# Set-up, first preparation and first body as one section with an order of its own

**Profile.** The page is one execution under the profiler, slowest core; times in us unless marked ns, Lnnn a source line. Parts: engine busy times, 40 slices in busy tenths (PEclk is TensorE's granted clock), DMA queues, the critical chain, the costliest instruction groups (busy, mean ns, idle before and its releaser), DMA issues.

```text
span 921.9 us, 16110 instructions
## 1 busy us (share of the span) xinstructions
PE 845.1 (92%) x5128; PEld 523.8 (57%) x5128; DVE 647.4 (70%) x2312; ACT 645.3 (70%) x1416; POOL 346.9 (38%) x284
## 2 busy tenths in 40 slices
PE   6788999999999999999999999999599799999994
PEld 3546575765757667575665757656454344444442
DVE  2688889898998989889898898989653322222221
ACT  3766888888888889889898898887652233333331
POOL 2321454444544444453445534444043222222222
PEclk9999999999999999999999999999799999999998
DMA  9648062451633426244161440427523535454540
GB/s 330 238 158 243 24 185 78 129 168 52 195 86 122 144 69 202 66 143 120 66 184 49 136 116 24 127 56 268 215 59 69 127 61 88 87 86 78 92 73 0
DMA packets 56082, 110.98 MB, mean 120 GB/s; under 512 B 6576, under 2 KB 8240, under 8 KB 55360
## 3 DMA queue, kind: packets, MB, share of 16 engines
q1 hardware_dynamic: 47680, 92.84, 33.3%
q0 software_dynamic: 8176, 16.85, 9.6%
q10 hardware_dynamic: 144, 0.26, 0.1%
HBM read 47.22 MB, written 64.55 MB: 121 GB/s over the span
## 4 chain that ended last, share of the span: by engine, by line
PE 65%; DVE 15%; ACT 8%; DMA 4%; POOL 4%; issue 3%; SPq 1%; DVEq 0%; ACTq 0%; POOLq 0%
PE bank L119 16%; PE bank L976 12%; PE bank L125 10%; PE bank L997 6%; POOL t_small L2524 3%; PE bank L501 2%; PE bank L669 2%; ACT t_arena L2149 2%; DVE t_small L1310 2%; PE bank L569 2%; PE bank L538 1%; PE bank L562 1%; DMA t_arena<-xs_scratch 1%; PE bank L512 1%; PE bank L631 1%
## 5 line engine op out<-in xcount | busy, mean ns | idle before, releaser
L119 PEld LDWEIGHTS bank<-t_arena 128*128 128x128 bf16 (+1 forms) x1536 | 123.1, 123 | 114.3 <-issue 32.3
L119 PE MATMUL bank<-t_arena 128*128 128x128 bf16 (+1 forms) x1536 | 157.0, 238 | 16.9 <-ACT t_arena L2159 6.6
L976 PE MATMUL bank<-t_arena 128*128 x248 | 111.9, 594 | 2.4 <-ACT t_arena L2468 2.4
L125 PEld LDWEIGHTS bank<-t_ident,t_arena 128*128 128x128 f32 x618 | 71.9, 141 | 63.8 <-issue 39.2
L125 PE MATMUL bank<-t_ident,t_arena 128*128 128x128 f32 x618 | 98.4, 279 | 8.9 <-DVE t_arena L1095 1.9
L2650 POOL DMA_INDIRECT out_x<-t_arena,t_tokx x31 | 48.0, 1548 | 138.2 <-DVE t_small L1945 128.2
L2459 ACT ACTIVATE t_arena<-bank 128x256 f32<-128x256 f32 x31 | 11.9, 383 | 96.4 <-PE bank L976 96.4
L1948 DVE TENSOR_TENSOR t_arena<-t_arena,bank 128x256 f32<-128x256 f32 x31 | 13.0, 421 | 94.3 <-ACT t_arena L2459 94.3
L976 PEld LDWEIGHTS bank<-t_arena 128*128 128x128 f32 x248 | 44.6, 190 | 47.3 <-issue 47.3
L2532 POOL TENSOR_TENSOR t_small<-t_small,t_half 128x8 f32<-128x8 f32 x15 | 26.2, 1749 | 113.0 <-DVE t_small L1310 113.0
L997 PE MATMUL bank<-t_arena 128*128 x124 | 58.4, 594 | 0.5 <-ACT t_arena L2454 0.5
(11 more groups left out here) (815 smaller groups left out, 2241.2 us busy)
## 6 DMA issues: line engine op xcount, KB each, us to landing
xs_scratch<-t_arena SPq DMA_DIRECT2D x16, 2064.0 KB, 11.8
t_arena<-xs_scratch SPq DMA_DIRECT2D x39, 258.0 KB, 2.8
t_arena<-in_gate_up SPq DMA_DIRECT2D x32, 256.0 KB, 3.8
wm_scratch<-t_arena SPq DMA_DIRECT2D x30, 256.0 KB
t_arena<-wm_scratch SPq DMA_DIRECT2D x5, 1536.0 KB, 10.9
t_arena<-in_wmod SPq DMA_DIRECT2D x5, 1024.0 KB, 10.4
t_arena<-in_down SPq DMA_DIRECT2D x16, 256.0 KB, 3.1
out_x<-t_arena SPq DMA_DIRECT2D x16, 256.0 KB, 2.0
```

What stands on the lines that cost most here:

```text
L119: mm = pe.matmul(bank[:, s], lhs[:, s], rhs[:, s], start=True, stop=True)
L125: mm = pe.transpose(bank[:, 128 * k:128 * k + 128], src[:, 128 * k:128 * k + 128], idn)
L976: mm = pe.matmul(AA(u)[:, :], xT[u % 2][:, 128 * k:128 * k + 128], w_e[:, bass.ds(which[u], 1), 512 * k:512 * k + 512], start=(k == 0), st ...
```

**Timings so far.**

| | us |
|---|---|
| median of 3 runs | 925.0 |
| lowest, highest | 924.95, 927.04 |
| profiled execution, its own time | 923.61 |
| its span | 921.9 |
| TensorE busy | 845.1 (92%) |
| VectorE busy | 647.4 (70%) |
| ScalarE busy | 645.3 (70%) |
| GpSimd busy | 346.9 (38%) |

**Reference program.**

```python
mod = silu(c) @ wmod                       # six rows of 512: sa, ca, ga, sb, cb, gb
h = layernorm(x) * (1 + ca) + sa
q, k, v = split(silu(h @ W_qkv))           # 4 heads of 128
q = q / (norm(q) + 1e-5); k = k / (norm(k) + 1e-5)
lr0, lr1, lr2 = softplus(h @ W_lr + b_lr + base)
# for each chunk, in order:
gate, hb, dhidden = k @ w0, k @ w2, v @ w1.T
w1 += ns5((silu(gate) * hb * lr1).T @ v)
w0 += ns5((k * lr0).T @ dgate_before_act)
w2 += ns5((k * lr2).T @ (dhidden * silu(gate)))
w0, w1, w2 = each renormed to its first column norms
o = silu(q @ w0) * (q @ w2) @ w1
# then out norm, W_proj, x + ga * out, second layernorm, top-2 experts, gb
def ns5(G):                                # bf16, two steps
    X = G / (norm(G) + 1e-7)
    for _ in range(2):
        A = X @ X.T
        X = 3.4445 * X + (-4.775 * A + 2.0315 * (A @ A)) @ X
    return X
```

**Modification.** Set-up, preparation of chunk 0 and body 0 are written out as one section on each engine, and the loop starts at c = 1, with the same order within each body as before. Inside the section:

- The keys are projected first, then the transposed weights W1 and W0, then the values; the keys' and values' transposes and the forward matmuls follow. The queries' projection is done in body 0, and their transposes after the norms of two gradients.
- The norm of the first keys is taken apart (four columns of `n8`), and that of the first queries later, with steps and semaphores of its own (`Q0_ACT`, `Q0_DVE`, `Q0_POOL`).
- SyncE loads the values' weights where it loaded the queries', and the other way round.
- Modulation rows, constants and the steps of the three Newton-Schulz chains stand in another order, W1's transposes at the end ahead of W2's.

`nth` counts chunk 0 by tables of its own. The core of the diff:

```diff
+Q0_ACT = ("sq",)
+Q0_DVE = ("n8", "e", "r")
+Q0_POOL = ("p",)
+PREP_FIRST_PE = ("T", "m13", "m23", "kT", "vT", "m03", "qT")
+PREP_FIRST_ACT = ("hT", "raw1", "sq", "raw2", "kT", "vT", "kl2", "kl0", "vl", "raw0", "qT")
+FIRST = {PREP_PE: PREP_FIRST_PE, PREP_ACT: PREP_FIRST_ACT}
 def nth(table, n, step):
+    if n == 0:
+        table = FIRST.get(table, table)
     return n * len(table) + table.index(step) + 1
...
             turned(pe, B2, W[2], 4, ident[:, :]).then_inc(set_pe, 1)
+            pe.wait_ge(prep_act, nth(PREP_ACT, 0, "hT"))
+            pe.wait_ge(s_lr, 16)
+            for k in range(4):
+                q = slice(32 * k, 32 * k + 32)
+                mm = pe.matmul(P0[q, 0:128], wlr[:, k, :], hT[0][:, 128 * k:128 * k + 128], start=True, stop=True)
+            mm.then_inc(rate_pe, 1)
+            pe.wait_ge(s_wqkv[1], 16)
+            pe.matmul(P1[:, :], hT[0][:, 0:128], wqkv[1][:, 0, :], start=True, stop=False)
...
+            pe.matmul(P1[:, :], hT[0][:, 384:512], wqkv[1][:, 3, :], start=False, stop=True).then_inc(prep_pe, 1)
+            turned(pe, B1, W[1], 4, ident[:, :]).then_inc(set_pe, 1)
             turned(pe, B0, W[0], 4, ident[:, :]).then_inc(set_pe, 1)
+            pe.wait_ge(s_wqkv[2], 16)
+            pe.matmul(P0[:, :], hT[0][:, 0:128], wqkv[2][:, 0, :], start=True, stop=False)
...
+            turned(pe, P1, raw[1], 4, ident[:, :]).then_inc(prep_pe, 1)
+            turned(pe, P2, raw[2], 4, ident[:, :]).then_inc(prep_pe, 1)
+            heads(pe, B0, kT[0], W[0]).then_inc(fwd_pe, 1)
+            heads(pe, B1, vT[0], WT[1]).then_inc(fwd_pe, 1)
+            pe.wait_ge(s_wqkv[0], 16)
+            pe.matmul(P2[:, :], hT[0][:, 0:128], wqkv[0][:, 0, :], start=True, stop=False)
+            heads(pe, B2, kT[0], W[2]).then_inc(fwd_pe, 1)
...
+            heads(pe, B2, kl2[0], dhm).then_inc(n2_pe, 1)
+            pe.wait_ge(mod_act, nth(MOD_ACT, 0, "v2"))
+            pe.matmul(A0[:, :], sel4, rowp[2], start=True, stop=True).then_inc(mod_pe, 1)
+            pe.matmul(P2[:, :], hT[0][:, 256:384], wqkv[0][:, 2, :], start=False, stop=False)
+            pe.matmul(P2[:, :], hT[0][:, 384:512], wqkv[0][:, 3, :], start=False, stop=True).then_inc(prep_pe, 1)
...
+            dve.tensor_reduce(n8[:, 4:8], h4(sqp[:, 512:1024]), AX, ALU.add).then_inc(prep_dve, 1)
+            dve.tensor_scalar(n8[:, 4:8], n8[:, 4:8], 1e-5, None, ALU.add).then_inc(prep_dve, 1)
+            dve.reciprocal(r8[:, 4:8], n8[:, 4:8]).then_inc(prep_dve, 1)
+            dve.tensor_tensor(h4(raw[1]), h4(raw[1]), bc(r8[:, 4:8]), ALU.mult).then_inc(prep_dve, 1)
...
+            dve.wait_ge(q0_act, nth(Q0_ACT, 0, "sq"))
+            dve.tensor_reduce(n8[:, 0:4], h4(sqp[:, 0:512]), AX, ALU.add).then_inc(q0_dve, 1)
...
+            act.activation(raw[0], P2[:, :], ACT.Silu).then_inc(prep_act, 1)
+            act.activation(sqp[:, 0:512], raw[0], ACT.Square).then_inc(q0_act, 1)
...
+            pool.tensor_tensor(n8[:, 4:8], n8[:, 4:8], half[:, 0:4], ALU.pow).then_inc(prep_pool, 1)
...
+            for c in range(1, NC - 1):
...
-            proj(0)
+            proj(2)
             fast(1)
             sp.dma_start(blr[:, :], A["b_lr"].to_broadcast([128, 12])).then_inc(s_blr, 16)
-            proj(2)
+            proj(0)
```

More of the change, by code:

```diff
@@ L327, in adaln_block @@
         dn_dve = sem("dn_dve")
+        q0_act = sem("q0_act")
+        q0_dve = sem("q0_dve")
+        q0_pool = sem("q0_pool")
         block = ctx.enter_context(nc.Block())
@@ L361, in _ @@
             mm.then_inc(set_pe, 1)
[L362 to L363 removed]
+            pe.wait_ge(s_w[2], 16)
             turned(pe, B2, W[2], 4, ident[:, :]).then_inc(set_pe, 1)
[L365 to L381 removed]
@@ new lines, in _ @@
+            for j in range(4):
+                q = slice(32 * j, 32 * j + 32)
+                mm = pe.matmul(A0[q, :], cb32[:, q], wm[2][:, 512 * j:512 * j + 512], start=True, stop=True)
+            mm.then_inc(mod_pe, 1)
+            pe.matmul(P2[:, :], hT[0][:, 128:256], wqkv[0][:, 1, :], start=False, stop=False)
+            pe.wait_ge(prep_act, nth(PREP_ACT, 0, "kl2"))
+            pe.wait_ge(fwd_dve, nth(FWD_DVE, 0, "dhm"))
+            pe.wait_ge(fwd_act, nth(FWD_ACT, 0, "hbs"))
+            heads(pe, B2, kl2[0], dhm).then_inc(n2_pe, 1)
@@ new lines, in _ @@
+            pe.wait_ge(fwd_dve, nth(FWD_DVE, 0, "hid"))
+            pe.wait_ge(prep_act, nth(PREP_ACT, 0, "vl"))
+            pe.wait_ge(fwd_dve, nth(FWD_DVE, 0, "dgt"))
+            heads(pe, B1, hid, vl[0]).then_inc(n1_pe, 1)
+            pe.wait_ge(fwd_dve, nth(FWD_DVE, 0, "dgb"))
+            heads(pe, B0, kl0[0], dgb).then_inc(n0_pe, 1)
+            pe.wait_ge(s_wm[4], 16)
+            for j in range(4):
+                q = slice(32 * j, 32 * j + 32)
+                mm = pe.matmul(A1[q, :], cb32[:, q], wm[4][:, 512 * j:512 * j + 512], start=True, stop=True)
@@ new lines, in _ @@
+            mm.then_inc(mod_pe, 1)
+            pe.wait_ge(s_wm[3], 16)
+            pe.wait_ge(mod_dve, nth(MOD_DVE, 0, "g2c"))
+            for j in range(4):
+                q = slice(32 * j, 32 * j + 32)
+                mm = pe.matmul(A0[q, :], cb32[:, q], wm[3][:, 512 * j:512 * j + 512], start=True, stop=True)
+            mm.then_inc(mod_pe, 1)
+            pe.wait_ge(n1_dve, nth(N1_DVE, 0, "rs"))
+            pe.matmul(B1[:, 0:4], ones[:, :], nss[1], start=True, stop=True).then_inc(n1_pe, 1)
@@ new lines, in _ @@
+            pe.wait_ge(n2_dve, nth(N2_DVE, 0, "xn"))
+            turned(pe, B2[:, 0:256].bitcast(BF16), NX[2], 4, identb[:, :]).then_inc(n2_pe, 1)
+            pe.wait_ge(mod_act, nth(MOD_ACT, 0, "v4"))
+            for k in range(4):
+                mm = pe.matmul(A1[:, k:k + 1], rowp[4][:, 128 * k:128 * k + 128], sel4[:, 0:1], start=True, stop=True)
+            mm.then_inc(mod_pe, 1)
+            pe.wait_ge(n2_act, nth(N2_ACT, 0, "XT0"))
+            heads(pe, B2, NXT[2], NXT[2]).then_inc(n2_pe, 1)
@@ new lines, in _ @@
+            pe.wait_ge(s_wm[5], 32)
+            pe.wait_ge(mod_dve, nth(MOD_DVE, 0, "cb"))
+            for j in range(4):
+                q = slice(32 * j, 32 * j + 32)
+                mm = pe.matmul(A1[q, :], cb32[:, q], wm[5 + j // 2][:, 512 * (j % 2):512 * (j % 2) + 512], start=True, stop=True)
+            mm.then_inc(mod_pe, 1)
+            pe.wait_ge(n1_act, nth(N1_ACT, 0, "XT0"))
+            heads(pe, B1, NXT[1], NXT[1]).then_inc(n1_pe, 1)
+            pe.wait_ge(prep_dve, nth(PREP_DVE, 1, "hA"))
@@ new lines, in _ @@
+            pe.wait_ge(prep_act, nth(PREP_ACT, 0, "qT"))
+            turned(pe, P0, hA, 4, ident[:, :]).then_inc(prep_pe, 1)
+            pe.wait_ge(mod_act, nth(MOD_ACT, 0, "v5"))
+            pe.matmul(A1[:, :], sel4, rowp[5], start=True, stop=True).then_inc(mod_pe, 1)
+            pe.wait_ge(n1_act, nth(N1_ACT, 0, "NA0"))
+            heads(pe, B1, NA[1], NA[1]).then_inc(n1_pe, 1)
+            pe.wait_ge(n2_dve, nth(N2_DVE, 0, "tt0"))
+            heads(pe, B2, NTT[2], NX[2]).then_inc(n2_pe, 1)
@@ new lines, in _ @@
+            pe.wait_ge(n0_dve, nth(N0_DVE, 0, "xn"))
+            turned(pe, B0[:, 0:256].bitcast(BF16), NX[0], 4, identb[:, :]).then_inc(n0_pe, 1)
+            pe.wait_ge(prep_act, nth(PREP_ACT, 1, "hT"))
+            for k in range(4):
+                q = slice(32 * k, 32 * k + 32)
+                mm = pe.matmul(P0[q, 0:128], wlr[:, k, :], hT[1][:, 128 * k:128 * k + 128], start=True, stop=True)
+            mm.then_inc(rate_pe, 1)
+            pe.matmul(P1[:, :], hT[1][:, 0:128], wqkv[1][:, 0, :], start=True, stop=False)
@@ new lines, in _ @@
+            pe.wait_ge(n0_act, nth(N0_ACT, 0, "XT0"))
+            heads(pe, B0, NXT[0], NXT[0]).then_inc(n0_pe, 1)
+            pe.matmul(P2[:, :], hT[1][:, 0:128], wqkv[0][:, 0, :], start=True, stop=False)
+            pe.wait_ge(n0_act, nth(N0_ACT, 0, "NA0"))
+            heads(pe, B0, NA[0], NA[0]).then_inc(n0_pe, 1)
+            pe.wait_ge(rate_act, nth(RATE_ACT, 1, "lrT"))
+            pe.matmul(P0[:, 0:12], lrT[:, :], selr[:, 0:12], start=True, stop=True).then_inc(rate_pe, 1)
+            pe.wait_ge(n1_dve, nth(N1_DVE, 0, "tt0"))
@@ new lines, in _ @@
+            pe.wait_ge(n2_act, nth(N2_ACT, 0, "NA1"))
+            heads(pe, B2, NA[2], NA[2]).then_inc(n2_pe, 1)
+            pe.wait_ge(n1_act, nth(N1_ACT, 0, "XT1"))
+            heads(pe, B1, NXT[1], NXT[1]).then_inc(n1_pe, 1)
+            pe.matmul(P1[:, :], hT[1][:, 128:256], wqkv[1][:, 1, :], start=False, stop=False)
+            pe.wait_ge(n1_act, nth(N1_ACT, 0, "NA1"))
+            heads(pe, B1, NA[1], NA[1]).then_inc(n1_pe, 1)
+            pe.wait_ge(n0_act, nth(N0_ACT, 0, "XT1"))
+            heads(pe, B0, NXT[0], NXT[0]).then_inc(n0_pe, 1)
@@ new lines, in _ @@
+            pe.wait_ge(rate_dve, nth(RATE_DVE, 1, "z"))
+            pe.matmul(P0[:, :], hT[1][:, 0:128], wqkv[2][:, 0, :], start=True, stop=False)
+            pe.wait_ge(n0_dve, nth(N0_DVE, 0, "tt1"))
+            heads(pe, B0, NX[0], NTT[0]).then_inc(n0_pe, 1)
```

(138 more changed lines are left out.)

2102 lines of the change are left out of this document (1014 added, 1088 removed).

**Outcome.** Faster: a run takes 1.3% less time than it did.

The new kernel took 913.3 us (median; 910.3 to 915.4 in four runs) against 925.1 us, a ratio of 0.987 (95% interval 0.985 to 0.989): 11.8 us less. 919.5 us had been predicted, with a range down to 914.0, so the gain is about twice the forecast one. Measured again later it took 912.2 us (910.2 to 913.0) against 924.6, a ratio of 0.986 (0.985 to 0.988).

The account below looks back on a forecast made before the run. No engine was full; one chain from weight transfer to first forward matmul was taken to bound the start. Its 5.5 us lead, with 2 us price and 2 us gain in body 0, passed to the end: 919.5 us, range 914.0 to 923.5.

Parts of the forecast that it names:

- the sum of body 0: First body, 50.7 us before: 2 us price and 2 us gain, so the second body starts about 5.5 us earlier.
- the price of the queries: First body: projection (3.5 us), transposes (0.6) and three VectorE steps move in, partly filling gaps; 2 us lost.
- a denser order: First body: reordered modulation rows fill other TensorE gaps; 2 us gained.
- some 8: First body before the change: us that TensorE was read to idle, 3.9 of 18.0 in its first stretch.
- Keys complete 4.4 us earlier: Preparation: key weights used at once from 14.79 us, so the keys end near 19.4 instead of 23.82.
- the first forward matmul 5.5 us earlier: End of preparation: near 26.5 us against 32.05, with 1.6 us from the smaller keys-only norm included.
- 0.9 us for a projection group: Preparation, TensorE: four key groups of about 0.9 us each, after rate 0.4, ending near 19.4 us.
- the sum had 7.1: Preparation: the way from keys complete near 19.4 us, through norm and transposes ending near 25, to forward matmul near 26.5.
- nine tenths in all their slices: Later bodies, order kept: TensorE nine tenths busy or more, so they pass the 5.5 us lead to the end.

**Why the prediction was wrong.**

What made the measured 11.8 us twice the forecast is body 0, the first body of the loop. From its first forward matmul to that of the second body it took 50.7 us before and 43.8 us after, in both profiles of the new kernel: 6.9 us, the largest single part of the gain, where nothing had been forecast. The rest is the lead of the preparation ahead of it, 2.8 and 5.1 us in the two profiles, and 0.9 us in the body behind it. With only the new order of body 0 on the old preparation the kernel took 918.8 us against 924.6. With only the new preparation, and the queries' steps placed in the old order of body 0, it took 927.6 us. The preparation gives its lead only because the queries' projection leaves it, and here that paid only with the new order of body 0, which has room for it.

**The step that failed: the sum of body 0.** The prediction took 2 us as the price of the queries there and 2 us as the gain of a denser order, so body 0 would keep its 50.7 us. It lost 6.9 us with the queries in it. The gain of the order was mis-sized: it is 6.1 us (50.7 to 44.6 us with the new order alone). The waits of TensorE in that stretch could have been summed before predicting. They come to 10.6 us, as the idle time does, where "some 8" was read, and each of the larger ones ends in work of another engine that stands in an order which can be changed. About half of the 6.1 us is one fault: on VectorE the clamp of modulation row 5, needed only by the experts, stood with the router's weights ahead of the last sum of squares, on which the scaling of the new weights waits. With that block alone moved behind the weights body 0 took 47.8 us and the kernel 921.0 us against 924.6. The other half was not split by a run; the trace shows the waits for ScalarE's copies and for the normalised gradient gone.

**The price of the queries was wrong in its sign.** In body 0 they cost nothing: with their four projection groups put ahead of the first forward matmul, in an otherwise new kernel, the first forward matmul came at 31.9 us, body 0 took 44.6 us and the kernel 918.1 us. With them inside, body 0 takes 43.8 us. They run where TensorE else waits 1.9 us for VectorE's first squared sum. With four matmuls put in the same places whose result nobody reads, on the old preparation, body 0 went from 44.6 to 43.8 us, since the passes behind the wait ran at full speed (16 of them in 2.03 us instead of 2.84). These 0.8 us are read from one profile of each kernel; in the times (918.8 and 918.2 us) they can't be told from scatter.

**The preparation was right in its total and not in its parts.** Keys complete 4.4 us earlier and the first forward matmul 5.5 us earlier, at 26.5 us, had been predicted. The two profiles show keys complete at 23.57 and 21.31 us against 23.82, only 0.3 and 2.5 us earlier, and forward matmuls at 29.21 and 26.95 against 32.05, so 2.8 and 5.1 us. What was missed is that TensorE ran slowly at first: the sum counted 0.9 us for a projection group, and the first ones took about twice that. In the first of the two profiles they also began late, at 17.3 us instead of near 15, as the passes ahead of them were slow too. In return the way from the complete keys to the first forward matmul fell from 8.2 to 5.6 us, where the sum had 7.1. The profile of the kernel before is an early one: in three profiles of kernels with the old preparation the first forward matmul came at 32.6 to 33.0 us, so against those the lead is 3.4 to 6.0 us. With the queries ahead the keys were complete at 21.98 us, and the first forward matmul was still where it was before (31.9 us), so it is the removal of the queries, and not the keys' place by itself, that makes nearly all of the lead.

**The later bodies passed the lead on.** It is 9.7 us at the second forward matmul and 10.8 us at the copy of the last new weights. Body 1 took 38.9 us instead of 39.8: before, its first eight passes took 1.92 us instead of 1.13, behind TensorE's wait of 3.0 us. The page does not show nine tenths in all their slices, as the prediction read: the slice from 645 to 668 us, in the last of them, shows five tenths, and the lead passed through it all the same.

**Why the range missed.** The new time lies 0.7 us under the range's lower end of 914.0. The range allowed a gain of 11 us, while the sum set the 6.9 us of body 0 to zero; with them, and the preparation's 2.8 to 5.1 us, the sum would have come to 913 to 915 us.

**Clock.** In body 0 before, the granted clock of TensorE was 0.95 on average, and 0.57 in the stretch from 64 to 68 us behind a wait of 1.3 us, where the two passes of a projection group took 2.02 us instead of 1.08:

```profile
63.55 0.40 PE L119 MATMUL bank<-t_arena 128*128 128x128 bf16 x4 [1.29 <-ACT t_arena L2157]
...
65.52 2.02 PE L608 MATMUL bank<-t_arena 128*128 128x512 f32 x2
...
72.08 1.08 PE L637 MATMUL bank<-t_arena 128*128 128x512 f32 x2
```

In the new body 0 it is 1.00 throughout. The slow and the fast passes are those of the lower and the upper of its two levels, 1.2 and 2.4 GHz. The Trainium skill, page "TensorE: Matmul & The Clock Gate", section "Part 1: The HAM clock gate", says that the throttled state is the default and activity releases it. In body 0 the trace agrees: the slow passes stand behind waits, and filling one wait took them away. Not every wait of that size did it: ahead of the transposes of the first keys TensorE waited 1.9 us on the old preparation too, and the first forward matmuls behind them ran at full speed (eight passes in 1.16 us). How much the clock gave by itself in the new kernel was not measured: with the new order alone, body 0 gained 6.1 us while its clock read 0.96 instead of 0.95.

**What to carry to other kernels.**

Sum the waits of the bounding engine in the stretch that a reordering touches, one by one, and look at what stands ahead of each releaser in its own engine's fixed order. Work that nobody needs soon, ahead of the last step of a carried chain, costs nearly its length: here a VectorE block of 3.4 us, moved away, made the body 2.95 us shorter, and gave 0.6 us of that back in the next body. Work moved into a stretch where TensorE waits may be free, or better than free, as it keeps the clock at its upper level. Ahead of the same stretch the queries' 3.5 us of projection put 4.3 us between the complete keys and the first forward matmul. So price a moved block by the waits at its new place and not by its own length. And treat a new order and what is moved into it as one change: the new order alone gave 5.7 us, the new preparation with one placing of the queries in the old order lost 3.0, and together they gave 12.4.

**What the runs showed of the hardware that had not been expected.**

- TensorE ran its first passes at half speed for a stretch that differs between executions of one kernel. In one profile of the new kernel two 128x512 passes took 2.08 us at 17.26 us and full speed came near 22.5 us, although TensorE had been busy for 7.8 of the 9 us from 9 to 18 us. In the other a modulation row at 9.58 us ran at full speed, the passes from 15.13 us slowly, and full speed came back near 20 us. It is no mark of the new order: with only the new body, or with only row 5 moved, two such passes took 2.08 us as well, at 15.44 and 15.47 us. The granted-clock column (the third last) shows 1.00 from 9 to 22 us in the first profile, so the duration of the passes tells what the column does not:

```profile
9.00:13.00 4.00, 3.82 (x21) 2.05 (x17) 0.00 (x0) 1.17 (x2) 0.00 (x0) 1.00 1.13 343
13.00:18.00 5.00, 4.01 (x22) 2.99 (x22) 0.23 (x2) 2.10 (x6) 0.00 (x0) 1.00 1.09 347
18.00:22.00 4.00, 4.00 (x7) 1.78 (x6) 1.18 (x5) 0.78 (x2) 1.83 (x1) 1.00 1.06 384
```

The Trainium skill, page "TensorE: Matmul & The Clock Gate", warns in section "Part 1: The HAM clock gate" that on this chip the clock events in a trace have been seen to be unreliable; this trace agrees. The new kernel's times spread over 5.2 us in four runs. Its two profiled executions are 5.3 us apart, of which 2.3 us are there at the first forward matmul and 2.9 us arise in the experts.
- 3.5 us of added TensorE work made a body 0.85 us shorter (44.62 to 43.77 us in the profiles), as it filled a wait of 1.90 us and the granted clock of body 0 went from 0.96 to 1.00.
